# Start addresses of the on-chip tensors moved by 64 bytes in a three-stage decoder layer on one core

## The chip, the core and the metric

The kernel runs on one core of one Trainium2 chip. The metric is the device time in microseconds (us) of one execution. The core has a matrix engine (TensorE, PE in the rows; its weight loads are PEld), a vector engine (VectorE, DVE), an activation engine (ScalarE, ACT), GpSimd (POOL) and a queue of transfers (SyncE, SP). They share the on-chip memory SBUF, 128 partitions in which every tensor of the kernel has a start address; a tensor's address is the same in all partitions.

## The reference

One decoder layer in float32 on `x` of 16 x 256 x 512:

```
x = x + A(layernorm(x))            # time mixing, K, V, R projections to 1024, exp, two cumulative sums, sigmoid(R) * A/B, projection back to 512
x = x + X(layernorm(x), ctx, fside)# cross attention: softmax((Q K^T + fside)/sqrt(32)) V, output projection
x = x + F(layernorm(x))            # sigmoid(r) * (relu(k)^2 @ Wv), r and k from shifted mixes of x
```

## The kernel before, in words

The 4096 rows are handled in 8 tiles of two sequences (512 rows). Three passes run one after the other over the 8 tiles: `attention_pass`, `cross_pass`, `ffn_pass`. Each engine has its own instruction list, written by hand; semaphores tie them together.

Every float32 product is made of three matmuls, because each operand is split into a high and a rest part (`_hi`, `_lo`): high x high, high x rest, rest x high. The helper `three` (lines 80 to 82) issues them for one bank; the output products do the same in a loop of their own (lines 398, 1124, 1674). Each matmul loads a 128x128 block of weights (the **stationary** operand) and then streams 512 or 256 columns (the **moving** operand). In the profile's rows the moving operand's name stands first: `bank<-a_xu_hi,a_wk_hi` moves `xu_hi` past a block of `wk_hi`.

In the attention pass a tile has 8 chunks of the inner width 1024. Per chunk PE does 12 matmuls each for k, v and r (`project`) and 12 for the output of the chunk two back (`output`); in chunks 3 to 6 it also turns a quarter of the next tile (4 short transposes, `turn`). The turned and normalised input is held in two pairs of buffers: even tiles use `xt_hi`, `xt_lo`, odd tiles use `xu_hi`, `xu_lo`. `project` of a chunk waits until VectorE has finished with the bank of the chunk before; VectorE handles one chunk after another, plus statistics in chunk 0 and the residual of the tile before in chunk 1.

In the cross pass a tile has 48 query matmuls (`m`, `xt`), 48 score matmuls of 256 columns (`q` stationary, turned context `ct` moving), 48 context matmuls of 256 columns (`cx` stationary, turned probabilities `pt` moving) and 48 output matmuls (`pc` stationary, `l` moving). In the ffn pass a tile has 48 matmuls each for receptance (`mixed_r` stationary, `wr` moving), key (`wk` stationary, `mixed_k` moving) and value (`k` stationary, `wv` moving).

**Where the tensors lie.** `Shared` allocates one large area, `slots`, which starts at byte 16512, a multiple of 128; every tensor in it starts at a multiple of 8192 behind that. The other tensors are allocated on top of it, one after the other, by the function `sb` of each pass. Before each, `even` adds a pad of 32 bytes if that is needed to start at a multiple of 64. The first tensor that a pass allocates starts at byte 152640, which is 64 past a multiple of 128, and since the large ones are multiples of 128 long, so do nearly all that follow. Start addresses modulo 128, as the allocator gives them:

| pass | tensors | before | after |
|---|---|---|---|
| all | everything in `slots` (weights of all passes, `a_xt`, `b_xt`, `b_m`, `b_l`, `b_q`, `c_mixed_r`, `c_wr/wk/wv`), `ident_sb`, `xin`, `xres`, `k_or_row` | 0 | 0 |
| attention | `wo`, `xu`, `bo`, `trem`, `mask`, `ss`, `y` | 64 | 0 |
| attention | `eu`, `euv`, `yy`, `ee`, `sv` | 0 | 0 |
| cross | `ct`, `pt` (high and rest) | 64 | 64 |
| cross | `cx`, `pc` (high and rest), `fs`, `pr` | 64 | 0 |
| ffn | `mixed_k`, `gate`, `grec`, `ka`, `k` | 64 | 0 |
| attention, cross | small ones (`col`, `nbr`, `negw`, `rq`, `nb`, ...) | multiples of 64 | multiples of 32 |

So PE meets these pairs of offsets before (moving, stationary): 0 and 0 in even attention tiles, in the query and in the receptance; 64 and 0 in odd attention tiles, in the scores and in the key; 0 and 64 in the cross output and in the value; 64 and 64 in the attention output and in the context product.

Of the kernel before, what the change touches and what calls it, by code (L numbers as in the profile page):

```python
# [14 lines left out]
F32 = mybir.dt.float32  # L15
# [5 lines left out]
P = 128  # L21
B, T, C = 16, 256, 512
# [12 lines left out]
LN_SHIFT = 21  # L35
TABLES = "natural_log_exp_and_others"
LAG = 2
HALF = 32

def wait(eng, sem, value):
# [65 lines left out]
class Shared:  # L107
# [70 lines left out]
        self.ffn_in = ctx.enter_context(nc.semaphore("ffn_in"))  # L178
        self.x2_in = ctx.enter_context(nc.semaphore("x2_in"))

    def even(self, ctx, name):

        if -(-self.nc.sbuf_base // HALF) % 2:
            ctx.enter_context(self.nc.sbuf_tensor(name, [P, HALF // 4], F32))

    def slot(self, name, dt, j, n=1):

# [4 lines left out]
def attention_pass(nc, sh, x, w_kvr, wo_t, cols, bo_b, trem, scanmask, ident, x1, cross):  # L192
# [2 lines left out]

    with ExitStack() as ctx:
        def sb(name, shape, dt=F32):
            sh.even(ctx, "a_before_" + name)
            return ctx.enter_context(nc.sbuf_tensor("a_" + name, shape, dt))

        def sem(name):
# [3 lines left out]
        w_hi = {m: sh.slot(f"a_w{m}_hi", F32R, 2 * j, 2) for j, m in enumerate(WM)}  # L205
        w_lo = {m: sh.slot(f"a_w{m}_lo", F32R, 6 + 2 * j, 2) for j, m in enumerate(WM)}
        w_raw = {m: sh.slot(f"a_w{m}_raw", F32, 6 + 2 * j, 2) for j, m in enumerate(WM)}
        sh.even(ctx, "a_before_wo")
        wo_base = -(-nc.sbuf_base // HALF) * HALF
        sb("wo", [P, 2, HC, C])  # L210
        wo_hi = nc.alloc_sbuf_tensor_at("a_wo_hi", [P, HC, C], F32R, offset=wo_base)
        wo_lo = nc.alloc_sbuf_tensor_at("a_wo_lo", [P, HC, C], F32R, offset=wo_base + HC * C * 4)
        wo_raw = nc.alloc_sbuf_tensor_at("a_wo_raw", [P, HC, C], F32, offset=wo_base + HC * C * 4)

        xin, xres, id_sb, stats, mv, rstd, half, eps = (
            sh.xin, sh.xres, sh.id_sb, sh.stats, sh.mv, sh.rstd, sh.half, sh.eps)
        xt_hi = (sh.slot("a_xt_hi", F32R, 12), sb("xu_hi", [P, KC, N], F32R))
        xt_lo = (sh.slot("a_xt_lo", F32R, 13), sb("xu_lo", [P, KC, N], F32R))
        bo_sb, trem_sb, mask_sb = sb("bo", [P, C]), sb("trem", [P, T]), sb("mask", [P, BT * (T + 1)])
        col = sb("col", [P, 5, HC])  # L220
# [658 lines left out]
def cross_pass(nc, sh, x1, ctx_in, ctx_t, fside, x2, ffn):  # L879
# [8 lines left out]

    with ExitStack() as ctx:
        def sb(name, shape, dt=F32):  # L890
            sh.even(ctx, "b_before_" + name)
            return ctx.enter_context(nc.sbuf_tensor("b_" + name, shape, dt))

        def sem(name):
# [7 lines left out]
        ct, cx = sh.slot("b_ct", F32, 8), sh.slot("b_cx", F32, 9)  # L902
        out_row, id_sb, xin, xres, stats, mv, rstd, half, eps = (
            sh.out_row, sh.id_sb, sh.xin, sh.xres, sh.stats, sh.mv, sh.rstd, sh.half, sh.eps)
        qb, rk_row, bqk = sh.qb, sh.rk_row, sh.bqk
        row_product = sb("row_product", [P, C])
        q_hi, q_lo = sh.slot("b_q_hi", F32R, 12), sh.slot("b_q_lo", F32R, 13)
        ct_hi, ct_lo = sb("ct_hi", [P, KC, N], F32R), sb("ct_lo", [P, KC, N], F32R)
        cx_hi, cx_lo = sb("cx_hi", [P, SUB, C], F32R), sb("cx_lo", [P, SUB, C], F32R)
        fs, pr = sb("fs", [P, SUB, T]), sb("pr", [P, SUB, T])  # L910
        pt_hi, pt_lo = sb("pt_hi", [P, BT, 2 * T], F32R), sb("pt_lo", [P, BT, 2 * T], F32R)
# [644 lines left out]
def ffn_pass(nc, sh, x2, x3):  # L1556
# [3 lines left out]

    with ExitStack() as ctx:  # L1561
        def sb(name, shape, dt=F32):
            sh.even(ctx, "c_before_" + name)
            return ctx.enter_context(nc.sbuf_tensor("c_" + name, shape, dt))

        def sem(name):
# [6 lines left out]
            sh.mu_sb, sh.id_sb, sh.xin, sh.xres, sh.stats, sh.mv, sh.rstd, sh.half, sh.eps)  # L1573
        xt, diff, mixed = sh.xt, sh.diff, sh.mixed
        m_hi = {"r": sh.mr_hi, "k": sb("mixed_k_hi", [P, KC, N], F32R)}
        m_lo = {"r": sh.mr_lo, "k": sb("mixed_k_lo", [P, KC, N], F32R)}
        gate, grec = sb("gate", [P, SUB, C]), sb("grec", [P, SUB, C])
        ka = sb("ka", [P, 2, N])
        k_hi, k_lo = sb("k_hi", [P, KC, N], F32R), sb("k_lo", [P, KC, N], F32R)
# [331 lines left out]
def decoder(nc, a, out):  # L1911

    x1 = nc.dram_tensor("x_after_attention", (B, T, C), F32, kind="Internal").ap()
    x2 = nc.dram_tensor("x_after_cross", (B, T, C), F32, kind="Internal").ap()
    with ExitStack() as ctx:
        sh = Shared(nc, ctx)
        attention_pass(nc, sh, a["x"], {m: a["w_" + m] for m in "kvr"}, a["wo_t"], a["cols"], a["bo_b"], a["trem"],
                       a["scanmask"], a["ident"], x1,
                       dict(wq=a["xwq"], wk=a["xwk"], wv=a["xwv"], wo=a["xwo"], biases=a["xbias"], bo=a["xbo_b"]))
        cross_pass(nc, sh, x1, a["ctx"], a["ctx_t"], a["fside"], x2,  # L1920
                   dict(r=a["fr"], k=a["fk"], v=a["fv"], mu=a["mu"]))
        ffn_pass(nc, sh, x2, out)
# [60 lines left out]
```

## Time and profile before

| | before |
|---|---|
| median of 3 runs | 1392.02 us (1391.82 to 1393.67) |
| profiled execution, its own time | 1394.05 us |
| span in that profile | 1392.1 us |
| PE busy | 1341.4 us, 96% |
| DVE busy | 1095.7 us, 79% |
| ACT busy | 812.4 us, 58% |
| POOL busy | 633.6 us, 46% |
| mean DMA share | q1, 22.9% of 16 engines |
| granted TensorE clock, mean | 0.994 |

The profile's times run from the first instruction. About 0 to 60 us the weights arrive; the attention pass lasts until about 760 us, the cross pass until about 1100 us and the ffn pass until the end. Matmuls overlap in the records: the time between the starts of two is shorter than the duration shown of one, so the distance from start to start, the pitch, is what a matmul costs.

### The profile page before, as it was taken

Reading aid. Unit: us, or ns where it says so; the run is one execution under the profiler, and the core shown is the slowest. Engines: PE = TensorE matmul, PEld = TensorE weight load, DVE = VectorE, ACT = ScalarE, POOL = GpSimd, SP = SyncE. Lnnn points to the kernel's source line nnn. Section 1 sums busy time; section 2 is a strip of 40 time slices with the busy share of each in tenths; the row PEclk is TensorE's granted clock in tenths of the full one; section 3 lists DMA queues with packets and bytes.
Section 4 is the critical chain, followed back from the end, with each engine's and each line's share of the span. In section 5 each row is a group of like instructions: output and inputs, shape, how many; then the busy total and the mean of one; then the engine's idle time right before and its main releaser. Section 6 shows DMA issues by size and latency. Waiting matters only on the chain. (4 is left out here: it accounts for less than half of the span.)

```text
span 1392.1 us, 19348 instructions
## 1 busy us (share of the span) xinstructions
PE 1341.4 (96%) x6330; PEld 1101.0 (79%) x6330; DVE 1095.7 (79%) x1782; ACT 812.4 (58%) x1555; POOL 633.6 (46%) x558
## 2 busy tenths in 40 slices
PE   5899999999999999999999989999999899999998
PEld 4777788887888878888886878888888778888886
DVE  6999989889898898998988865656554677777764
ACT  5865666656656565666566454444446276666664
POOL 4664344443443434434345444433446455555551
PEclk9999999999999999999999999999999999999999
DMA  9000101001001010010140454433342212222212
GB/s 348 6 31 1 61 31 61 1 31 60 30 15 45 31 60 0 30 60 0 51 169 1 166 227 167 154 140 136 132 162 107 91 61 91 90 90 90 91 61 91
DMA packets 54539, 113.92 MB, mean 82 GB/s; under 512 B 2768, under 2 KB 7120, under 8 KB 52560
## 3 DMA queue, kind: packets, MB, share of 16 engines
q1 hardware_dynamic: 54480, 113.22, 22.9%
q8 instruction: 26, 0.43, 0.1%
q14 instruction: 33, 0.27, 0.1%
HBM read 88.05 MB, written 25.17 MB: 81 GB/s over the span
## 5 line engine op out<-in xcount | busy, mean ns | idle before, releaser
L815 POOL TENSOR_TENSOR a_ss<-a_ss,a_eu 128x512 f32<-128x512 f32 x64 | 82.5, 1289 | 282.1 <-DVE a_ss L627 282.1
L609 DVE SCALAR_TENSOR_TENSOR bank<-bank,k_or_row 128x510 f32<-128x510 f32 x192 | 132.2, 688 | 57.5 <-ACT k_or_row L491 54.4
L820 POOL TENSOR_TENSOR a_sv<-a_sv,a_euv 128x512 f32<-128x512 f32 x64 | 82.7, 1292 | 119.2 <-DVE a_sv L644 119.2
L491 ACT ACTIVATE k_or_row<-bank 128x512 f32<-128x512 f32 x192 | 113.8, 593 | 18.0 <-PE bank L82 14.1
L511 ACT ACTIVATE bank<-bank,a_nbr 128x510 f32<-128x510 f32 x64 | 42.2, 660 | 115.7 <-DVE bank L609 115.7
L398 PE MATMUL bank<-a_wo_hi,a_y_hi 128*128 128x512 f32 x256 | 103.3, 403 | 0.0
L398 PE MATMUL bank<-a_wo_hi,a_y_lo 128*128 128x512 f32 x256 | 100.2, 391 | 0.0
L398 PE MATMUL bank<-a_wo_lo,a_y_hi 128*128 128x512 f32 x256 | 100.1, 391 | 0.0
L1507 POOL TENSOR_TENSOR b_cx_lo<-b_cx,b_cx_hi 128x512 fp32r<-128x512 f32 x32 | 40.8, 1303 | 123.9 <-ACT b_cx_hi L1201 123.9
L824 POOL TENSOR_TENSOR a_y_lo<-a_yy,a_y_hi 128x512 fp32r<-128x512 f32 x64 | 85.9, 1342 | 2.0 <-ACT a_y_hi L534 2.0
L523 ACT ACTIVATE bank<-a_ss 128x512 f32<-128x512 f32 x64 | 38.5, 602 | 74.9 <-DVE a_ss L650 74.9
L627 DVE TENSOR_TENSOR_SCAN a_ss<-a_mask,a_ee 128x514 f32<-128x514 f32 x64 | 78.6, 1229 | 2.2
L644 DVE TENSOR_TENSOR_SCAN a_sv<-a_mask,a_ee 128x514 f32<-128x514 f32 x64 | 78.6, 1229 | 2.2
L1878 POOL TENSOR_TENSOR c_diff<-c_xt 128x512 f32<-128x512 f32 x28 | 33.2, 1186 | 82.7 <-ACT c_xt L1712 82.7
L1883 POOL TENSOR_TENSOR c_mixed_k_lo<-c_mixed_k,c_mixed_k_hi 128x512 fp32r<-128x512 f32 x32 | 53.3, 1695 | 26.8 <-ACT c_mixed_k_hi L1718 26.8
L506 ACT ACTIVATE a_ee<-a_ee,a_col 128x512 f32<-128x512 f32 x64 | 46.4, 725 | 27.8 <-DVE a_ee L615 27.3
L1309 DVE TENSOR_TENSOR b_pc_lo<-bank,b_pc_hi 128x512 fp32r<-128x512 f32 x32 | 22.1, 690 | 51.3 <-ACT b_pc_hi L1223 51.3
L1223 ACT ACTIVATE b_pc_hi<-bank 128x512 fp32r<-128x512 f32 x32 | 19.1, 597 | 71.1 <-PE bank L82 71.1
L1502 POOL TENSOR_TENSOR b_ct_lo<-b_ct,b_ct_hi 128x512 fp32r<-128x512 f32 x32 | 41.3, 1311 | 36.5 <-ACT b_ct_hi L1196 36.5
L398 PEld LDWEIGHTS bank<-a_wo_hi,a_y_lo 128*128 128x128 f32 x256 | 48.1, 188 | 10.6
L398 PEld LDWEIGHTS bank<-a_wo_lo,a_y_hi 128*128 128x128 f32 x256 | 48.2, 188 | 10.0 <-issue 0.5
L398 PEld LDWEIGHTS bank<-a_wo_hi,a_y_hi 128*128 128x128 f32 x256 | 48.1, 188 | 9.9 <-issue 0.5
(244 smaller groups left out, 4735.9 us busy)
## 6 DMA issues: line engine op xcount, KB each, us to landing
xres<-in_x SPq DMA_DIRECT2D x8, 1024.0 KB, 5.4
x_after_attention<-xres SPq DMA_DIRECT2D x8, 1024.0 KB, 4.3
xin<-x_after_attention SPq DMA_DIRECT2D x8, 1024.0 KB, 5.5
b_ct<-in_ctx_t SPq DMA_DIRECT2D x8, 1024.0 KB, 6.3
b_cx<-in_ctx SPq DMA_DIRECT2D x8, 1024.0 KB, 7.9
xres<-x_after_attention SPq DMA_DIRECT2D x8, 1024.0 KB, 5.7
x_after_cross<-xres SPq DMA_DIRECT2D x8, 1024.0 KB, 4.4
xin<-x_after_cross SPq DMA_DIRECT2D x8, 1024.0 KB, 5.5
```

Source lines behind the costliest of these rows:

```text
L398: last = te.matmul(acc[s][:, :], a[:, c % 2, t], b[:, c, :], start=(c == 0 and a is y_hi and b is wo_hi), stop=(c == HC - 1 and a is y_lo))
L491: sc.activation(u3[:, :, 1:], ps[m][:, :, :], ACT.Copy, scale=MIX[m]).then_inc(left[m], 1)
L506: sc.activation(ee3[:, :, 1:], ee3[:, :, 1:], ACT.Exp, bias=col[:, 1, c:c + 1]).then_inc(e_exp, 1)
L511: sc.activation(ps["r"][:, :, 0:T - 1], ps["r"][:, :, 0:T - 1], ACT.Exp, bias=nbr[:, c:c + 1], scale=-1.0).then_inc(r_exp, 1)
L609: ve.scalar_tensor_tensor(out=ps[m][:, :, 0:T - 1], in0=ps[m][:, :, 1:T], scalar=1.0 - MIX[m], in1=u3[:, :, 0:T - 1], op0=ALU.mult, op1=AL ...
L627: ve.tensor_tensor_scan(ss[:, :], mask_sb[:, :], ee[:, :], 0.0, ALU.mult, ALU.add).then_inc(s_scan, 1)
L644: ve.tensor_tensor_scan(sv[:, :], mask_sb[:, :], ee[:, :], 0.0, ALU.mult, ALU.add).then_inc(sv_scan, 1)
L815: gp.tensor_tensor(ss3[:, :, 0:T], ss3[:, :, 0:T], eu[:, :, :], ALU.add).then_inc(b_done, 1)
L820: gp.tensor_tensor(sv3[:, :, 0:T], sv3[:, :, 0:T], euv[:, :, :], ALU.add).then_inc(a_done, 1)
L824: gp.tensor_tensor(y_lo[:, c % 2, :], flat(yy), y_hi[:, c % 2, :].bitcast(F32), ALU.subtract).then_inc(ylo_done, 1)
L1502: gp.tensor_tensor(ct_lo[:, k, :], ct[:, k, :], ct_hi[:, k, :].bitcast(F32), ALU.subtract).then_inc(ctlo_done, 1)
L1883: gp.tensor_tensor(m_lo[m][:, k, :], mixed[m][:, k, :], m_hi[m][:, k, :].bitcast(F32), ALU.subtract).then_inc(mlo_done[m], 1)
```

## The change

The function `even`, which padded every tensor to a multiple of 64, gives way to `at`, which pads only tensors of 256 or more elements, to a given offset from a multiple of 128: 0 for all, but 64 (`LINE // 2`) for the tensors whose names begin with `ct` or `pt` in the cross pass. Smaller tensors get no pad and so start at the next multiple of 32. Compared engine by engine, the two programs have the same instructions in the same order with the same waits; only the line numbers differ. What differs is the addresses in the table above.

```diff
--- before.py
+++ after.py
@@ -35,7 +35,7 @@
 LN_SHIFT = 21
 TABLES = "natural_log_exp_and_others"
 LAG = 2
-HALF = 32
+LINE = 128
 
 
 def wait(eng, sem, value):
@@ -178,10 +178,11 @@
         self.ffn_in = ctx.enter_context(nc.semaphore("ffn_in"))
         self.x2_in = ctx.enter_context(nc.semaphore("x2_in"))
 
-    def even(self, ctx, name):
-
-        if -(-self.nc.sbuf_base // HALF) % 2:
-            ctx.enter_context(self.nc.sbuf_tensor(name, [P, HALF // 4], F32))
+    def at(self, ctx, name, offset):
+
+        short = (offset - -(-self.nc.sbuf_base // 32) * 32) % LINE
+        if short:
+            ctx.enter_context(self.nc.sbuf_tensor(name, [P, short // 4], F32))
 
     def slot(self, name, dt, j, n=1):
 
@@ -195,7 +196,8 @@
 
     with ExitStack() as ctx:
         def sb(name, shape, dt=F32):
-            sh.even(ctx, "a_before_" + name)
+            if math.prod(shape[1:]) >= T:
+                sh.at(ctx, "a_before_" + name, 0)
             return ctx.enter_context(nc.sbuf_tensor("a_" + name, shape, dt))
 
         def sem(name):
@@ -205,8 +207,8 @@
         w_hi = {m: sh.slot(f"a_w{m}_hi", F32R, 2 * j, 2) for j, m in enumerate(WM)}
         w_lo = {m: sh.slot(f"a_w{m}_lo", F32R, 6 + 2 * j, 2) for j, m in enumerate(WM)}
         w_raw = {m: sh.slot(f"a_w{m}_raw", F32, 6 + 2 * j, 2) for j, m in enumerate(WM)}
-        sh.even(ctx, "a_before_wo")
-        wo_base = -(-nc.sbuf_base // HALF) * HALF
+        sh.at(ctx, "a_before_wo", 0)
+        wo_base = -(-nc.sbuf_base // 32) * 32
         sb("wo", [P, 2, HC, C])
         wo_hi = nc.alloc_sbuf_tensor_at("a_wo_hi", [P, HC, C], F32R, offset=wo_base)
         wo_lo = nc.alloc_sbuf_tensor_at("a_wo_lo", [P, HC, C], F32R, offset=wo_base + HC * C * 4)
@@ -888,7 +890,8 @@
 
     with ExitStack() as ctx:
         def sb(name, shape, dt=F32):
-            sh.even(ctx, "b_before_" + name)
+            if math.prod(shape[1:]) >= T:
+                sh.at(ctx, "b_before_" + name, LINE // 2 if name[:2] in ("ct", "pt") else 0)
             return ctx.enter_context(nc.sbuf_tensor("b_" + name, shape, dt))
 
         def sem(name):
@@ -1560,7 +1563,8 @@
 
     with ExitStack() as ctx:
         def sb(name, shape, dt=F32):
-            sh.even(ctx, "c_before_" + name)
+            if math.prod(shape[1:]) >= T:
+                sh.at(ctx, "c_before_" + name, 0)
             return ctx.enter_context(nc.sbuf_tensor("c_" + name, shape, dt))
 
         def sem(name):
```

## Rows read from the trace of the kernel before

**Rows 1.** The page, part 1: busy us, share of the span, instructions.

```profile
PE 1341.4 (96%) x6330; PEld 1101.0 (79%) x6330; DVE 1095.7 (79%) x1782; ACT 812.4 (58%) x1555; POOL 633.6 (46%) x558
```

**Rows 2.** Groups of matmuls by line and form: busy us, mean ns of one, idle before.

```profile
L81 PE MATMUL bank<-a_xu_lo,a_wv_hi 128*128 128x512 f32 x128 | 50.6, 396 | 0.0
...
L81 PE MATMUL bank<-c_mixed_k_lo,c_wk_hi 128*128 128x512 f32 x128 | 50.5, 394 | 0.0
...
L81 PE MATMUL bank<-c_wr_lo,c_mixed_r_hi 128*128 128x512 f32 x128 | 49.8, 389 | 0.0
...
L81 PE MATMUL bank<-a_xt_lo,a_wv_hi 128*128 128x512 f32 x128 | 49.8, 389 | 0.0
...
L80 PE MATMUL bank<-b_pt_hi,b_cx_hi 128*128 128x256 f32 x128 | 37.5, 293 | 8.8 <-DVE b_q_lo L1317 7.3 <-DVE b_pt_lo L1309 1.4
```

**Rows 3.** Timeline of PE, an even attention tile, chunk 0: start us, us, instruction.

```profile
204.75 0.39 PE L80 MATMUL bank<-a_xt_hi,a_wk_hi 128*128 128x512 f32 x1
...
207.51 0.39 PE L80 MATMUL bank<-a_xt_hi,a_wv_hi 128*128 128x512 f32 x1
...
212.95 0.39 PE L398 MATMUL bank<-a_wo_hi,a_y_hi 128*128 128x512 f32 x1
...
215.68 0.39 PE L80 MATMUL bank<-a_xt_hi,a_wk_hi 128*128 128x512 f32 x1
```

**Rows 4.** Timeline of PE, an odd attention tile, chunk 0 to chunk 1.

```profile
477.38 0.40 PE L80 MATMUL bank<-a_xu_hi,a_wk_hi 128*128 128x512 f32 x1
...
488.53 0.40 PE L80 MATMUL bank<-a_xu_hi,a_wk_hi 128*128 128x512 f32 x1
```

**Rows 5.** Timeline of PE: chunk 4 and next tile, tiles 5 and 6.

```profile
523.73 0.40 PE L80 MATMUL bank<-a_xu_hi,a_wk_hi 128*128 128x512 f32 x1
...
569.65 0.39 PE L80 MATMUL bank<-a_xt_hi,a_wk_hi 128*128 128x512 f32 x1
...
614.47 0.39 PE L80 MATMUL bank<-a_xt_hi,a_wk_hi 128*128 128x512 f32 x1
...
659.68 0.40 PE L80 MATMUL bank<-a_xu_hi,a_wk_hi 128*128 128x512 f32 x1
```

**Rows 6.** Timeline of DVE, tile 4: L609 after idle time, in brackets its releaser.

```profile
391.21 0.70 DVE L609 SCALAR_TENSOR_TENSOR bank<-bank,k_or_row 128x510 f32<-128x510 f32 x1 [1.19 <-ACT k_or_row L491]
...
425.68 0.70 DVE L609 SCALAR_TENSOR_TENSOR bank<-bank,k_or_row 128x510 f32<-128x510 f32 x1 [1.19 <-ACT k_or_row L491]
```

**Rows 7.** Waits of PE from 80 to 755 us: total, times, longest.

```profile
PE bank L363 <- DVE a_yy L666: 3.2, 8, 0.4
PE bank L80 <- DVE a_ee L639: 2.6, 6, 0.8
```

**Rows 8.** Timeline of PE, cross pass: context product, then scores.

```profile
947.72 0.28 PE L80 MATMUL bank<-b_pt_hi,b_cx_hi 128*128 128x256 f32 x1
...
949.03 0.29 PE L82 MATMUL bank<-b_pt_hi,b_cx_lo 128*128 128x256 f32 x1
...
961.10 0.28 PE L81 MATMUL bank<-b_ct_lo,b_q_hi 128*128 128x256 f32 x1
...
965.97 0.28 PE L82 MATMUL bank<-b_ct_hi,b_q_lo 128*128 128x256 f32 x1
```

**Rows 9.** Timeline of PE, ffn pass: a key chunk, then the value product.

```profile
1304.65 0.39 PE L81 MATMUL bank<-c_mixed_k_lo,c_wk_hi 128*128 128x512 f32 x1
...
1306.75 0.39 PE L81 MATMUL bank<-c_mixed_k_lo,c_wk_hi 128*128 128x512 f32 x1
...
1307.89 0.40 PE L1674 MATMUL bank<-c_wv_lo,c_k_hi 128*128 128x512 f32 x1
...
1318.43 0.40 PE L1674 MATMUL bank<-c_wv_hi,c_k_lo 128*128 128x512 f32 x1
```

**Rows 10.** The page, part 5: the two cumulative sums on DVE.

```profile
L627 DVE TENSOR_TENSOR_SCAN a_ss<-a_mask,a_ee 128x514 f32<-128x514 f32 x64 | 78.6, 1229 | 2.2
L644 DVE TENSOR_TENSOR_SCAN a_sv<-a_mask,a_ee 128x514 f32<-128x514 f32 x64 | 78.6, 1229 | 2.2
```

## The prediction

> **What bounds the kernel now.** I read the page first: PE is busy 96% of the span, the next engine 79% [rows 1], so a gain has to come out of PE's own time or out of the few waits on it. Then the groups of PE by line and form. The reader should compare matmuls of the same shape: moving `xt_lo` past `wv_hi` shows 389 ns, moving `xu_lo` past the same `wv_hi` shows 396 ns, `mixed_k_lo` past `wk_hi` 394, `wr_lo` past `mixed_r_hi` 389 [rows 2]. Same columns, same weights' shape, yet 7 ns apart. A duration includes overlap with the next matmul, so the cost is read from the timeline as distance from start to start.
>
> - Moving and stationary both at offset 0 (even attention tile, v and r): (212.95 - 207.51)/24 = 0.2267 us [rows 3].
> - Moving 64, stationary 0: the ffn key takes (1306.75 - 1304.65)/9 = 0.2333 us [rows 9]. An odd attention tile's chunk takes 488.53 - 477.38 = 11.15 us for 48 matmuls [rows 4]; an even tile's takes 215.68 - 204.75 = 10.93 us [rows 3]. The difference, 0.22 us over 36 projections, is 6 ns each.
> - Moving 0, stationary 64 (value): (1318.43 - 1307.89)/46 = 0.2291 us [rows 9].
> - Both 64 (attention output): (215.68 - 212.95)/12 = 0.2275 us, nearly as both 0 [rows 3].
> - 256 columns: both 64 (context product) (949.03 - 947.72)/11 = 0.1191 us; moving 64, stationary 0 (scores) (965.97 - 961.10)/43 = 0.1133 us [rows 8].
>
> So at 512 columns equal offsets are cheap and different ones dear, at 256 columns it is the other way round. After the change all 512-column pairs are 0 and 0, and both 256-column pairs are moving 64, stationary 0: each stands at the pair of offsets that is the cheaper in these rows.
>
> **What is on the path.** PE's gain counts only where PE sets the pace. In attention VectorE is without an idle row from 391.21 to 425.68, 34.5 us [rows 6], that is chunks 0 to 3 of tile 4, in which it also has the statistics and the residual; outside it waits about 1.19 us per chunk. At the end of that stretch PE waits for `yy` and `ee` [rows 7]. The waits are short, but they say that a faster PE would only wait longer there: in chunks 0 to 3 I take the gain as lost, but for the first product of chunk 0. The chunks 4 to 7 are PE's: they take 569.65 - 523.73 = 45.92 us in odd tile 5 and 659.68 - 614.47 = 45.21 us in even tile 6 with the same turns in them [rows 5].
>
> **The change part by part.** Instructions, their order and waits stay, so only durations can move. Against the profiled execution's own 1394.05 us (span 1392.1):
>
> 1. Attention, odd tiles 1, 3, 5. Chunks 4 to 7: 45.92 - 45.21 = 0.71 us, and 0.04 more for each of 4 seams, 0.87; chunk 0's first product 12 x 0.0066 = 0.08. That is 0.95 a tile, 2.85 for three.
> 2. Tile 7 prepares no next tile, so VectorE has no extra work and all 8 chunks count: 8 x (0.22 + 0.05) = 2.2 us.
> 3. Even tiles: only the seam, 4 x 4 x 0.04 = 0.65 us. Sum of attention 5.7.
> 4. Cross, context product: 8 x 48 = 384 matmuls, (0.1191 - 0.1133) = 5.8 ns each would be 2.2 us; I take 5 ns, 1.9 us, since starts are slower. PE waits here for `q_lo`, 7.3 us in all [rows 2], but that chain begins with the query and ends before the context product, so it does not eat this gain.
> 5. Cross, output: pairs go from 0/64 to 0/0, in pieces of 12 with a turn before each. By the settled pitches it is 384 x 2.4 ns = 0.9 us; with settling of 0.04 us in each of 32 pieces it is 0. I take 0.
> 6. Ffn. Key: 12 of the 48 run on from the receptance, 12 x 6.6 ns = 0.08; the other 36 come after turns, 36 x 6.6 = 0.24 less 0.12 for settling. Value: 46 x (0.2291 - 0.2267) = 0.11 less 0.04. That is 0.27 a tile, 2.2 us for 8. PE does not wait in the steady tiles.
> 7. Other engines' tensors: `ss` lies at 64 and `sv` at 0 and both sums take 1229 ns [rows 10], so I take 0. If small columns at multiples of 32 cost VectorE time, see below. Transfers land in tensors of the same rows and stay hidden behind the tile before; 0, and at the start of the kernel, where weights arrive, they bound nothing by address in any row; 0.
>
> Sum 5.7 + 1.9 + 2.2 = 9.8 us: 1394.05 - 9.8 = 1384.2 for the profiled execution, and 1392.02 - 9.8 = 1382.2 for the median, since a profiled one lies 2.0 us above it.
>
> Bounds of this case: if VectorE's stretch gives way too (4 odd tiles x 8 x 0.27 = 8.6, seams of even tiles 1.3) and cross and ffn give all (2.2 + 0.9 + 8 x 0.43 = 6.5), it is 16.4 us, 1375.6. If seams and settling eat more (attention 3 x 0.6 + 1.8, cross 1.0, ffn 1.0), it is 5.6 us, 1386.4. Its own range is 1377.5 to 1387.
>
> **The rivals.**
>
> *The offset is not the cause* (chance 0.20). [...] For it: nothing in the rows excludes it. [...] Then all pitches stay, and the time is 1392.0, within 1391 to 1393. [...]
>
> *VectorE becomes slower* (0.05), the other side. The small per-partition columns (`negw`, `col`, `nbr`) lose their multiple of 64. VectorE runs some 17 instructions a chunk; in the 3.2 chunks of each of 7 stretches where it sets the pace that is about 380. At 26 ns more each the 9.8 us are used up (9.8/380), at 50 ns the kernel takes 1392.0 - 9.8 + 19 = 1401. No row shows an effect of address on it [rows 10], but the small columns' is not tested.
>
> *Only the attention follows* (0.06): at 256 columns the pitch depends on something else and the ffn's pieces never settle. Then 5.7 us, 1386.3, still faster.
>
> **How the numbers follow.** Forecast as worked out, with its bounds: 0.69. Offset not the cause: 0.20. Only attention: 0.06. VectorE slower: 0.05. A measurement of this kernel can tell about 0.2%, 2.8 us, from no change. Faster by more than that: 0.69 + 0.06 = 0.75. Within: 0.20 less 0.01. Slower: 0.05 and that 0.01, for what I haven't thought of. The no-change case holds 0.20, so the range has to reach it: 1377.5 to 1392.5.
>
> **What would show it.** In the profile of the changed kernel: `xu` groups of L80 to L82 at 389 ns instead of 396; an odd tile's plain chunk 10.9 instead of 11.15 us; the key at 0.227 instead of 0.233, the value at 0.227 instead of 0.229; the context product at 0.114 instead of 0.119 us; VectorE's stretch in attention still 34.5 us, with PE's waits for `yy` and `ee` grown by some 0.5 us per odd tile. [...] If the pitches fall and the time doesn't, VectorE holds more of attention than chunks 0 to 3. If durations of VectorE rise, the small columns matter.

## The result, and the profile after

The changed kernel takes 1389.09 us (median of 10 runs, 1386.32 to 1390.22), the kernel before 1393.30 us in the runs beside it: ratio 0.9969, 95% interval 0.9960 to 0.9977. It is faster by 4.2 us, where 9.8 were forecast. The two profiled executions show spans of 1392.1 and 1387.3 us, 4.8 us apart.

The page of the changed kernel, part 1:

```profile
PE 1331.0 (96%) x6330; PEld 1099.2 (79%) x6330; DVE 1096.5 (79%) x1782; ACT 813.1 (59%) x1555; POOL 634.9 (46%) x558
```

PE has 10.4 us less busy time than in [rows 1], and only about half of it shows in the span: the pitches (the distance from the start of one matmul to that of the next) fell, and the time followed only in part. The groups of PE by form, which answer to [rows 2]:

```profile
L81 PE MATMUL bank<-a_xt_lo,a_wv_hi 128*128 128x512 f32 x128 | 50.4, 394 | 0.0
...
L81 PE MATMUL bank<-c_mixed_k_lo,c_wk_hi 128*128 128x512 f32 x128 | 49.9, 390 | 0.0
...
L81 PE MATMUL bank<-a_xu_lo,a_wv_hi 128*128 128x512 f32 x128 | 49.8, 389 | 0.0
L82 PE MATMUL bank<-c_wr_hi,c_mixed_r_lo 128*128 128x512 f32 x128 | 49.8, 389 | 0.0
...
L80 PE MATMUL bank<-b_pt_hi,b_cx_hi 128*128 128x256 f32 x128 | 37.2, 290 | 8.9 <-DVE b_q_lo L1320 7.5 <-DVE b_pt_lo L1312 1.4
```

`xu` fell from 396 to 389, the key from 394 to 390. But `xt_lo` past `wv_hi`, whose addresses did not move, rose from 389 to 394. That is tile 0 and not the addresses: from 42.3 to 45.2 us, right behind 2.04 us in which PE waited, the granted clock was 0.50, and three of the 128 matmuls of this group took 452, 628 and 628 ns there, 541 ns too much, which is 4.2 ns of the mean. From 60 us on the mean is 390. The kernel before has such a stretch too, about 38 to 40 us, also at 0.50, under another product. One of the three:

```profile
43.15 0.63 PE L81 MATMUL bank<-a_xt_lo,a_wv_hi 128*128 128x512 f32 x1
```

The waits of PE from 200 to 650 us, changed kernel:

```profile
PE bank L80 <- DVE a_ee L641: 4.3, 7, 0.9
PE bank L365 <- DVE a_yy L668: 2.6, 5, 0.5
```

The same stretch of the kernel before:

```profile
PE bank L363 <- DVE a_yy L666: 2.1, 5, 0.4
PE bank L80 <- DVE a_ee L639: 0.9, 3, 0.3
```

So in this stretch PE waited 3.9 us more, where its matmuls had become cheaper. Timeline of PE, changed kernel: first matmul of tiles 4 and 5, of chunk 4 of tile 5, and of tiles 6 and 7; then the first scores and the first receptance product:

```profile
386.71 0.39 PE L80 MATMUL bank<-a_xt_hi,a_wk_hi 128*128 128x512 f32 x1
...
477.52 0.39 PE L80 MATMUL bank<-a_xu_hi,a_wk_hi 128*128 128x512 f32 x1
...
524.17 0.39 PE L80 MATMUL bank<-a_xu_hi,a_wk_hi 128*128 128x512 f32 x1
...
569.36 0.39 PE L80 MATMUL bank<-a_xt_hi,a_wk_hi 128*128 128x512 f32 x1
...
660.19 0.39 PE L80 MATMUL bank<-a_xu_hi,a_wk_hi 128*128 128x512 f32 x1
...
799.98 0.28 PE L80 MATMUL bank<-b_ct_hi,b_q_hi 128*128 128x256 f32 x1
...
1103.43 0.39 PE L80 MATMUL bank<-c_wr_hi,c_mixed_r_hi 128*128 128x512 f32 x1
```

The same three boundaries in the kernel before:

```profile
387.37 0.39 PE L80 MATMUL bank<-a_xt_hi,a_wk_hi 128*128 128x512 f32 x1
...
800.76 0.28 PE L80 MATMUL bank<-b_ct_hi,b_q_hi 128*128 128x256 f32 x1
...
1105.74 0.39 PE L80 MATMUL bank<-c_wr_hi,c_mixed_r_hi 128*128 128x512 f32 x1
```

Up to the first scores the change gained 0.8 us, from there to the first receptance product 304.98 - 303.45 = 1.5 us, from there to the end of the span 286.36 - 283.87 = 2.5 us. (Of the 1.5 us only some 0.7 are the addresses'; the part on why the prediction was wrong shows it.) Inside attention the pair of tiles 4 and 5 took 569.65 - 387.37 = 182.28 us before [rows 5] and 569.36 - 386.71 = 182.65 us after. Even tile 6 took 90.03 us before [rows 5] and 90.83 after; odd tile 5 took 92.27 [rows 4, 5] and 91.84. Nothing was gained in such a pair, though every matmul of the odd tile is cheaper.

What holds the pace can be read off one chunk with a turn, tile 4, chunk 4 of the changed kernel. VectorE:

```profile
435.42 0.68 DVE L652 SCALAR_TENSOR_TENSOR a_ss<-bank,a_ss 128x512 f32<-128x512 f32 x1
437.29 0.70 DVE L611 SCALAR_TENSOR_TENSOR bank<-bank,k_or_row 128x510 f32<-128x510 f32 x1 [1.19 <-ACT k_or_row L493]
...
446.85 0.68 DVE L652 SCALAR_TENSOR_TENSOR a_ss<-bank,a_ss 128x512 f32<-128x512 f32 x1
448.72 0.70 DVE L611 SCALAR_TENSOR_TENSOR bank<-bank,k_or_row 128x510 f32<-128x510 f32 x1 [1.19 <-ACT k_or_row L493]
```

ScalarE at the same place:

```profile
436.13 0.60 ACT L525 ACTIVATE bank<-a_ss 128x512 f32<-128x512 f32 x1 [1.36 <-DVE a_ss L652]
436.67 0.59 ACT L493 ACTIVATE k_or_row<-bank 128x512 f32<-128x512 f32 x1
```

VectorE ends `denominator` (L652), ScalarE takes its logarithm (L525, 0.60 us) and, next in its list, copies the next chunk's product (L493, 0.59 us), and only then VectorE goes on. Its idle 1.19 us is the sum of these two instructions. It is a link of a ring of VectorE and ScalarE (a loop of instructions that wait for each other from chunk to chunk), 448.72 - 437.29 = 11.43 us around, and no slack at all. PE has no part in it here: its last matmul of the product that ScalarE copies at 448.10 starts at 446.28. All 192 of these copies, from the page, part 5, before and after; behind the second bar stands ScalarE's idle time ahead of them:

```profile
L491 ACT ACTIVATE k_or_row<-bank 128x512 f32<-128x512 f32 x192 | 113.8, 593 | 18.0 <-PE bank L82 14.1
```

```profile
L493 ACT ACTIVATE k_or_row<-bank 128x512 f32<-128x512 f32 x192 | 113.9, 593 | 7.2 <-PE bank L82 1.9
```

Before, 14.1 us of these waits were for PE, 8.8 us of them in tile 7 and most others in the last chunks of odd tiles and the first of even ones; after, 1.9 us are, and none in tiles 1 to 6. VectorE's idle rows of over 0.3 us in tiles 1 to 6 add up to 44.8 us before and 44.9 us after, nearly all of them 1.19 us long.

### The profile page after: what moved, and what is told of

Same layout as the page of the kernel before. It is cut to its first block and busy times, and to the rows that moved or that the text cites. A ratio compares the mean times of both kernels' runs of the same rounds, so it can differ in the third digit from the quotient of the medians.

```text
span 1387.3 us, 19348 instructions
## 1 busy us (share of the span) xinstructions
PE 1331.0 (96%) x6330; PEld 1099.2 (79%) x6330; DVE 1096.5 (79%) x1782; ACT 813.1 (59%) x1555; POOL 634.9 (46%) x558
## 5 line engine op out<-in xcount | busy, mean ns | idle before, releaser
L611 DVE SCALAR_TENSOR_TENSOR bank<-bank,k_or_row 128x510 f32<-128x510 f32 x192 | 132.9, 692 | 56.8 <-ACT k_or_row L493 53.7
L493 ACT ACTIVATE k_or_row<-bank 128x512 f32<-128x512 f32 x192 | 113.9, 593 | 7.2 <-PE bank L82 1.9
L513 ACT ACTIVATE bank<-bank,a_nbr 128x510 f32<-128x510 f32 x64 | 42.3, 661 | 122.4 <-DVE bank L611 122.4
L525 ACT ACTIVATE bank<-a_ss 128x512 f32<-128x512 f32 x64 | 38.7, 604 | 74.5 <-DVE a_ss L652 74.5
L508 ACT ACTIVATE a_ee<-a_ee,a_col 128x512 f32<-128x512 f32 x64 | 46.6, 727 | 30.4 <-DVE a_ee L617 30.4
L400 PEld LDWEIGHTS bank<-a_wo_hi,a_y_lo 128*128 128x128 f32 x256 | 48.0, 188 | 10.4
L80 PE MATMUL bank<-a_xu_hi,a_wv_hi 128*128 128x512 f32 x128 | 50.6, 396 | 5.3 <-DVE a_ee L641 5.3
```

Of the source, the lines that this page charges most:

```text
L80: pe.matmul(out, ah, bh, start=(j == 0), stop=False)
L400: last = te.matmul(acc[s][:, :], a[:, c % 2, t], b[:, c, :], start=(c == 0 and a is y_hi and b is wo_hi), stop=(c == HC - 1 and a is y_lo))
L493: sc.activation(u3[:, :, 1:], ps[m][:, :, :], ACT.Copy, scale=MIX[m]).then_inc(left[m], 1)
L611: ve.scalar_tensor_tensor(out=ps[m][:, :, 0:T - 1], in0=ps[m][:, :, 1:T], scalar=1.0 - MIX[m], in1=u3[:, :, 0:T - 1], op0=ALU.mult, op1=AL ...
```

## The experiments

Theory A: that ring sets the pace of attention's tiles 1 to 6, so cheaper matmuls end as waits. Theory B: the prediction's, chunks 4 to 7 belong to PE.
### One pass at a time

`e1` has the new addresses in the attention pass, `e2` in the other two. The edit, here of `e1`, puts the old pad back for the cross pass (and likewise for ffn):

```diff
-            if math.prod(shape[1:]) >= T:
-                sh.at(ctx, "b_before_" + name, LINE // 2 if name[:2] in ("ct", "pt") else 0)
+            sh.even(ctx, "b_before_" + name)
```

> The new start addresses in the attention pass alone; cross and ffn tensors stay where the kernel before has them. Theory A (in the attention pass a ring of VectorE and ScalarE sets the pace of tiles 1 to 6, and its 1.19 us idle per chunk is a link of the ring, no slack): the matmul pitch of the odd tiles falls from 0.2333 to 0.2267 us as in the changed kernel, yet the pass ends only about 0.8 us earlier, ratio to before 0.999 to 1.000. Theory B (the prediction's: chunks 4 to 7 and tile 7 belong to the matrix engine): 5.7 us less, ratio 0.996.

Measured: 1392.38 us beside 1393.72 for the kernel before, ratio 0.9991 (0.9982 to 1.0000). In its profile a pair of tiles takes 568.96 - 386.31 = 182.65 us, a plain chunk 10.88.

> The new start addresses in the cross and ffn passes alone. Theory A: these two give the whole measured gain, about 1.5 and 2.5 us, ratio about 0.997, the same as the whole change. Theory B: 4.1 us less of 9.8, also 0.997; so this run tells whether the parts add up, and e1 tells the theories apart.

Measured: 1390.58 us, ratio 0.9977 (0.9968 to 0.9986). The parts, 1.3 and 3.1 us, add up to the whole's 4.2 within their intervals. Attention gives a quarter of what B had (5.7), near A's 0.8; even the upper end of its interval, 2.5 us, is below half of B's.

### The ring made shorter by leaving work out

Both kernels leave out most of two clips: they touch 16 of 512 columns each.

```diff
-                ve.tensor_scalar(eu[:, :, :], eu[:, :, :], CLIP_LO, CLIP_HI, ALU.max, ALU.min).then_inc(eu_clip, 1)
+                ve.tensor_scalar(eu[:, :, 0:8], eu[:, :, 0:8], CLIP_LO, CLIP_HI, ALU.max, ALU.min).then_inc(eu_clip, 1)
-                ve.tensor_scalar(ee3[:, :, 1:], ee3[:, :, 1:], CLIP_LO, CLIP_HI, ALU.max, ALU.min).then_inc(e_clip, 1)
+                ve.tensor_scalar(ee3[:, :, 1:9], ee3[:, :, 1:9], CLIP_LO, CLIP_HI, ALU.max, ALU.min).then_inc(e_clip, 1)
```

> Leaves out part of the computation: the two clips of a chunk on VectorE touch 16 of 512 columns each, so VectorE has about 0.7 us less in each chunk of the attention pass; addresses as before. Theory A: the ring is shorter by about 0.6 us a chunk, so the matrix engine sets the pace of more chunks; even tiles gain least (already near 10.93 a plain chunk), the waits at the chunks 2 and 3 shrink: tiles 1 to 6 become 2 to 4 us shorter in all each pair, 1382 to 1388. Theory B: VectorE had slack outside chunks 0 to 3, so only those shrink, by about 0.6 us x 3 in each tile up to the 0.6 to 1.7 us of wait there, 1385 to 1388.

> The same part of the computation left out (clips on 16 of 512 columns), with the new addresses. Theory A: with the ring lightened the cheaper matmuls now count in full: plain chunks 10.88, chunks with a turn about 11.36 instead of 11.43; against the lightened kernel with the old addresses 8 to 11 us less in all (4 of cross and ffn, 4 to 7 of attention, where the unlightened pair differs by 0.8). Theory B: the lightening changes the gain little, 4 to 6 us less than the lightened old one. Theory C (the attention's gain was eaten by VectorE instructions that became 5 ns longer at the new addresses, whatever the ring): the difference in attention stays 0.8 us, 4.5 in all.

Measured: old addresses 1382.88 us (ratio 0.9928), new addresses 1371.51 us (0.9843): 11.4 us apart, where the unlightened kernels are 4.2 apart. B had 4 to 6, C 4.5; both fall. A had 8 to 11, a little too low. Timeline of PE, old addresses, lightened: first matmul of tiles 4, 5 and 6, and the same with new addresses:

```profile
379.35 0.39 PE L80 MATMUL bank<-a_xt_hi,a_wk_hi 128*128 128x512 f32 x1
...
468.69 0.40 PE L80 MATMUL bank<-a_xu_hi,a_wk_hi 128*128 128x512 f32 x1
...
559.64 0.39 PE L80 MATMUL bank<-a_xt_hi,a_wk_hi 128*128 128x512 f32 x1
```

```profile
376.05 0.39 PE L80 MATMUL bank<-a_xt_hi,a_wk_hi 128*128 128x512 f32 x1
...
465.02 0.39 PE L80 MATMUL bank<-a_xu_hi,a_wk_hi 128*128 128x512 f32 x1
...
554.00 0.39 PE L80 MATMUL bank<-a_xt_hi,a_wk_hi 128*128 128x512 f32 x1
```

The pair takes 180.29 us with the old and 177.95 us with the new addresses. Once the ring is shorter than PE's chunk, the odd tile's 1.97 us and the even tile's 0.37 us are real. VectorE's idle rows are no longer all 1.19 us there: in tiles 1 to 6 many of them are 1.3 to 2.2 us, since now ScalarE and VectorE wait for PE.

### The difference of the start addresses

Each of these gives the named tensors a place modulo 256 (or 512) in the cross and ffn passes; `e5`:

```diff
-                sh.at(ctx, "b_before_" + name, LINE // 2 if name[:2] in ("ct", "pt") else 0)
+                sh.at(ctx, "b_before_" + name, {'ct': 0, 'cx': 128, 'pt': 0, 'pc': 0}.get(name[:2], 128), 256)
-                sh.at(ctx, "c_before_" + name, 0)
+                sh.at(ctx, "c_before_" + name, {'mi': 0, 'k_': 0}.get(name[:2], 128), 256)
```

`e6` has ct 160, cx 128, pt 160, pc 96, mixed_k 160, k 96; `e7` ct 64, cx 128, pt 64, all others 128; `e16`, modulo 512, ct 64, cx 128, pt 64, pc, mixed_k and k 384.

> Start address of the moving operand less that of the stationary one, modulo 256, is set to 128 in the cross scores, context and output and in the ffn key and value; the attention pass and the query and receptance stay at difference 0. Theory D (only the place modulo 128 counts, as the prediction had it): difference 128 is difference 0, so key, value and output stay at 0.227 us and the products of 256 columns are at 0.120. Theory E (the difference modulo 256 counts; so far 0 gives 0.2267, 64 gives 0.2291, 192 gives 0.2333 at 512 columns, and 0.120, 0.1175, 0.1133 to 0.1153 at 256): a value of its own, between those of 64 and 192: about 0.231 and 0.1165.

> The same differences set to 32. Theory D: what counts is the 64-byte half in which a read starts; 160 and 96 modulo 256 are both 32 modulo 64, so key and value might differ from each other (160 lies in the lower half of a 128-byte line as 128 does: 0.227; 96 in the upper: 0.229). Theory E: the difference alone counts, so key, value and output have one pitch between those of 0 and 64, about 0.228, and scores and context one pitch of about 0.119.

> The changed kernel with the difference of start addresses, modulo 512, at 256 in the ffn key and value (cross output already is), and at 448 in the scores and the context product. If a multiple of 256 is what makes a pair of 512 columns cheap, key and value stay at 0.2267 us; if only difference 0 does, they rise as at 128 (0.231 to 0.235). At 448 the scores should show 0.1133 in some tiles and 0.1178 in others as in the kernel before, and the context product too.

The value product (48 matmuls on end) tells it best: from its 13th to its 47th start are 34 pitches. Timeline of PE in the changed kernel, in `e5`, in `e6` and in `e16`:

```profile
1306.55 0.39 PE L1678 MATMUL bank<-c_wv_hi,c_k_hi 128*128 128x512 f32 x1
...
1314.26 0.39 PE L1678 MATMUL bank<-c_wv_lo,c_k_hi 128*128 128x512 f32 x1
```

```profile
1308.90 0.39 PE L1678 MATMUL bank<-c_wv_hi,c_k_hi 128*128 128x512 f32 x1
...
1316.81 0.39 PE L1678 MATMUL bank<-c_wv_lo,c_k_hi 128*128 128x512 f32 x1
```

```profile
1307.89 0.40 PE L1678 MATMUL bank<-c_wv_hi,c_k_hi 128*128 128x512 f32 x1
...
1315.83 0.40 PE L1678 MATMUL bank<-c_wv_lo,c_k_hi 128*128 128x512 f32 x1
```

```profile
1305.38 0.39 PE L1678 MATMUL bank<-c_wv_hi,c_k_hi 128*128 128x512 f32 x1
...
1313.08 0.39 PE L1678 MATMUL bank<-c_wv_lo,c_k_hi 128*128 128x512 f32 x1
```

That is 0.2268 us at difference 0, 0.2326 at 128, 0.2335 at 32 and 0.2265 at 256; at 64, in the kernel before, the same 34 pitches of this tile give 0.2290 (0.2291 by [rows 9], which has 46 of them). Theory D falls: at 128 both operands start at multiples of 128 and the pitch is dear. What makes a pair of 512 columns cheap in these runs is a difference that is a multiple of 256. That it is the difference and not the place of one operand shows in the pairs that reach the same difference from other places: at 32 the key (160 and 128 modulo 256) and the value (128 and 96) both show 0.233 us, at 256 (modulo 512) the key (384 and 128) and the value (128 and 384) both settle at 0.227. The sizes that E gave for 128 and 32 were wrong (0.231 and 0.228). `e5`, `e6` and `e16` took 1392.88, 1392.05 and 1388.19 us in one run each, beside 1393.71 for the first two and 1394.17 for the last. One run tells little; the traces tell more: from the first receptance product to the end of the span `e5` takes 287.1 us and `e6` 287.5, more than the kernel before (286.4), and `e16` 283.8, as the changed kernel.

> The changed kernel with scores and context at difference 192 (turned context and turned probabilities at 64 modulo 256, the operand they meet at 128), all else at difference 0. Theory E: the scores go back from 0.1175 to 0.1133 to 0.1153 us and the context product goes there too: 768 matmuls x 2 to 4 ns = 1.7 to 3 us less than the changed kernel, about 1387. Theory D: the same pitches as in the changed kernel, 1389.

Measured: 1389.01 us, ratio 0.9969 (0.9957 to 0.9982), no different from the changed kernel's. E's forecast for it, 1.7 to 3 us less, was wrong: a few of the 24 pieces of the context product settled at 0.1133 us (4, where the changed kernel has 2), the others at 0.1178, and the scores stayed at 0.1178 in all full runs, and so they did at difference 448 in `e16`. Scores have two settled pitches, not one. Timeline of PE in the kernel before, two tiles, the first and the last of 13 rest products that lie 12 x 3 = 36 matmuls apart:

```profile
885.81 0.28 PE L81 MATMUL bank<-b_ct_lo,b_q_hi 128*128 128x256 f32 x1
...
889.89 0.28 PE L81 MATMUL bank<-b_ct_lo,b_q_hi 128*128 128x256 f32 x1
...
923.64 0.28 PE L81 MATMUL bank<-b_ct_lo,b_q_hi 128*128 128x256 f32 x1
...
927.88 0.28 PE L81 MATMUL bank<-b_ct_lo,b_q_hi 128*128 128x256 f32 x1
```

The same addresses give 4.08/36 = 0.1133 us in one tile and 4.24/36 = 0.1178 in the other. Of the 8 tiles before, 4 had the cheap one, of the changed kernel's none. So the scores became dearer by 0.2 us in each of four tiles (48 x 4.5 ns). It costs nothing. Timeline of PE in the kernel before: the first scores of the cheap tile and the start of the second half of its queries, the same of the dear tile, and the next first scores:

```profile
884.92 0.37 PE L80 MATMUL bank<-b_ct_hi,b_q_hi 128*128 128x256 f32 x1
...
896.96 0.50 PE L80 MATMUL bank<-b_xt_hi,b_m_hi 128*128 128x512 f32 x1
...
922.74 0.36 PE L80 MATMUL bank<-b_ct_hi,b_q_hi 128*128 128x256 f32 x1
...
934.77 0.50 PE L80 MATMUL bank<-b_xt_hi,b_m_hi 128*128 128x512 f32 x1
...
960.55 0.37 PE L80 MATMUL bank<-b_ct_hi,b_q_hi 128*128 128x256 f32 x1
```

The second half of the queries starts 12.04 and 12.03 us behind the first scores, and the tiles take 37.82 and 37.81 us: the 0.2 us that the cheap scores save are lost before that point, in the turns between the halves of the queries. What holds them there stays open. In the other old-address traces 5, 2 and all 7 of the seven full runs of scores are cheap (`e1`, `e3`, `e15`), and their tiles take 37.8 us all the same.

### The ring made shorter with all work done

`e9` moves the clip of `eu` from VectorE to GpSimd in every tile, `e13`, `e14` and `e15` from tile 1 on:

```diff
+            def clip_own(g):
+                pool.wait_ge(eu_exp, g + 1)
+                gp.tensor_tensor(scr[:, :], eps[:, 0:1], eps[:, 0:1], ALU.add)
+                gp.tensor_scalar(eu[:, :, :], eu[:, :, :], CLIP_LO, CLIP_HI, ALU.max, ALU.min).then_inc(eu_clip, 1)
...
+                    if not is_first(i):
+                        clip_own(g)
                     below(g)
                     above(g)
```

(VectorE's `weigh_own` then waits for `eu_clip`; the one-column addition into a new tensor `scr` only takes the wait.)

> The changed kernel with nothing left out, but the clip of the current exponentials (eu) moved from VectorE to GpSimd, which has time left in the attention pass. Theory A (VectorE's and ScalarE's ring sets the pace): the ring is 0.33 us a chunk shorter, plain chunks stay 10.88 with PE as their limit, chunks 3 to 6 fall from 11.43 to 11.37 and the waits in chunks 1 to 3 shrink by about 1 us a tile: 6 to 9 us less than the changed kernel, about 1381 to 1383. Theory B: only the stretch of chunks 0 to 3 gains, 0.33 x 3 x 6 = 6 us at most. If the two engines get in each other's way at the memory, the sums on VectorE grow and the gain is smaller.

Measured: 1389.19 us, ratio 0.9966 (0.9952 to 0.9980): no gain over the changed kernel, where A had 6 to 9 us. But tiles 2, 4 and 6 took 89.0 us each instead of 90.8; it was tile 0 that went from 94.7 to 103.0 us, since GpSimd, which takes 2.0 us for one clip, also splits the weights there.

> Nothing left out. The changed kernel with the clip of eu on GpSimd from tile 1 on (in tile 0 GpSimd splits weights, and the clip stays on VectorE). Theory A (the ring of VectorE and ScalarE sets the attention's pace once it is longer than the matrix engine's chunk): tiles 2 to 6 at 88.97 us as with the clip moved in every tile, tile 0 at 94.7 again: attention 10 to 13 us shorter than in the changed kernel, 1376 to 1379, the fastest so far with all work done.

Measured: 1379.43 us, ratio 0.9895 (0.9880 to 0.9910), 14.7 us below the kernel before with the reference's whole computation, and 0.4 us above A's range. In its trace tiles 2 to 6 take 89.0 to 89.4 us, tile 0 again 94.7.

> Nothing left out. The same with the cross pass's addresses of the run at difference 192, where the span was 1.1 us shorter: 0.3 to 1 us below the run before, within what can be told.

Measured: 1378.87 us, ratio 0.9893 (0.9878 to 0.9908), the fastest with all work done, though not told apart from `e13`.

> Nothing left out. The kernel before, old addresses, with the clip of eu moved in the same way. Theory A: its attention is bound by PE in nearly all chunks (even tiles 89.3, odd 90.95), and against it the new addresses now give their full 10 to 12 us, as between the two lightened kernels: 1387 to 1389. Theory F (the clip's 0.33 us is too little to free the ring): both pairs differ by 4 to 5 us as the unchanged kernels do.

Measured: 1390.91 us, ratio 0.9980 (0.9971 to 0.9989), 11.5 us above `e13`. Theory F falls. A's 1387 to 1389 was 2 us too low. One thing in this pair is not clean: the new tensor `scr` pushed `y` 64 bytes on, so in `e15` the attention output has difference 192 instead of 256, and its plain even chunk takes 10.98 us instead of 10.93. Timeline of PE, `e15`, tile 4, chunks 0 and 1, and tiles 5 and 6:

```profile
386.58 0.40 PE L80 MATMUL bank<-a_xt_hi,a_wk_hi 128*128 128x512 f32 x1
...
397.56 0.39 PE L80 MATMUL bank<-a_xt_hi,a_wk_hi 128*128 128x512 f32 x1
...
476.22 0.39 PE L80 MATMUL bank<-a_xu_hi,a_wk_hi 128*128 128x512 f32 x1
...
567.57 0.39 PE L80 MATMUL bank<-a_xt_hi,a_wk_hi 128*128 128x512 f32 x1
```

Over 64 chunks these 0.05 us are at most 3.2 us, so at least 8 of the 11.5 us are the change's. The pair of tiles takes 567.57 - 386.58 = 180.99 us here and 178.31 in `e13`, where the kernels with the clip in place have 182.28 and 182.65. The lightened pair has no such flaw.

## Why the prediction was right or wrong

**The pitches of 512 columns, right.** Where a run of matmuls is long enough to settle, they went to 0.227 us, as forecast: a plain odd chunk from 11.15 to 10.88 us, the value from 0.2290 to 0.2268 us. The key's pieces of 12 behind turns went from 0.2333 to between 0.2267 and 0.2313 us, since they settle only at their end. The rival that the offset is not the cause, whose 0.20 was an estimate and rests on no row, fell with them: between the two programs nothing differs but start addresses, and `xu_lo` past `wv_hi` went from 396 to 389 ns. The seam at the attention output went away, as the plain even chunk shows, 10.88 instead of 10.93. The reason was only half right: not the place modulo 128 counts but the difference of the pair, modulo 256. The change brought all pairs of 512 columns to differences of 0 or 256, since `slots` and the tensors that meet it all lie at 128 modulo 256 then.

**Ffn, right.** 2.2 us forecast, 2.5 measured; a tile of it went from 34.86 to 34.57 us. The last tile gained more than the others, since its value product had 0.233 us before and not 0.229.

**Cross, mis-sized.** 1.9 us forecast for the context product (term 4). The pass gained 1.5 in these two traces, but its first tile, which has 1.0 of that, takes 45.3 to 46.4 us in the traces with the old cross addresses and 45.2 to 46.6 in those with the new ones, so this is not the addresses' doing. The six tiles behind it take 224.95 to 225.06 us with the old and 224.38 to 224.53 with the new addresses (`e9` alone has 225.05 with the new ones): the change is worth 0.4 to 0.7 us there, 0.1 us a tile. The term took 5 ns for each context matmul. It got 2.2 at most: the settled pitch went from 0.1200 (the piece in [rows 8] averages 0.1191) to 0.1178, where 0.114 was expected. That 0.1133 was read from one tile of scores [rows 8], and the scores have two settled pitches.

**Attention, wrong, and this is the step that failed.** The prediction says of VectorE: "outside it waits about 1.19 us per chunk", and "The chunks 4 to 7 are PE's". The row was right and its reading wrong. The wait of 1.19 us is ScalarE's logarithm and copy, in the ring, and it is there before and after alike. The ring needs 11.43 us in a chunk with a turn; PE needed 11.59 in an odd tile and 11.41 to 11.44 in an even one. So in odd tiles PE was the slower by 0.16 us, in even ones the two were level. The late chunks did get shorter: chunks 4 to 7 of tile 5 took 569.36 - 524.17 = 45.19 us instead of 45.92. But the ring was behind after chunks 0 to 3, so this was waited for in the next tile: chunk 3 of an even tile went from 12.0 to 12.9 us. Even tiles grew by 0.8 to 0.9 us while odd ones shrank by 0.4 to 0.8, and tiles 1 to 6 together went from 548.97 to 549.57 us. 3.5 us of the forecast (terms 1 and 3) came out as nothing. Tile 7 was forecast at 2.2 us (term 2); its chunks did get 0.27 us shorter, but the bias product behind them now waits for `ee` 1.3 us instead of 0.4, which leaves 1.3 us. That wait, before and after:

```profile
PE bank L406 <- DVE a_ee L615: 0.4, 1, 0.4
```

```profile
PE bank L408 <- DVE a_ee L617: 1.3, 1, 1.3
```

The lightened pair and the moved clip show by test that the ring takes the gain: with the ring shortened the same addresses give 11.4 us. How the gain is handed on from tile to tile is read from the timelines. The measured 1389.09 us lies inside the recorded range only because that was widened for the no-change case; it is outside 1377.5 to 1387, the forecast's own.

**VectorE slower by the small columns, no.** Its instruction means in the attention pass differ by up to 6 ns between the two profiles, but that is a difference between executions: its most frequent instruction (L609 before, L611 after) takes 688 ns before and 692 after, but 689 in `e1`, with the attention addresses of the changed kernel, and 692 in `e15`, with the old ones.

## What to carry to other kernels

An idle time that has the same length in every round of a loop can be a link and no slack, as the 1.19 us were here (0.60 of the logarithm and 0.59 of the copy): add up what the other engine does in it before you count on it. Where the bottleneck engine has 96% and the next 79%, the next may still be in a ring that is level with it, and then a gain has to be taken on both: here addresses alone gave 4.2 us, a moved clip with old addresses about 3 in 1394 (`e15`, with its dearer attention output), and both 14.7. If operand addresses are padded, pad for the difference of the pair that meets in the array, and write down modulo what (here 256); one new tensor of a single column (`scr`) cost 0.05 us a chunk.

## What the runs showed of the hardware that I had not expected

A stream of loads and matmuls of 512 columns, three in turn over one bank, settles at a pitch that depends on the difference of the two start addresses in SBUF: 0.2265 to 0.2268 us at 0 (the changed kernel) and at 256 bytes (`e16`), 0.2290 at 64 (the kernel before), 0.2326 at 128 (`e5`), 0.2333 at 192 (the kernel before) and 0.2335 at 32 (`e6`). These are the value product's or, at 192, the key's; in `e15` the attention output, from other places, has 0.2333 at 192 too. At 64 there is a second pitch: the value product of the last tile, before which nothing is turned, keeps to 0.233 us in the kernel before and in `e1`, `e3` and `e15`, where the seven tiles ahead of it have 0.229. With 256 columns it is 0.1200 at 0 (context product of the kernel before), 0.1183 to 0.1200 at 128 (`e5`), 0.1167 at 32 (`e6`), and 0.1133 or 0.1178 at 64 and 192 (scores of the kernel before, context product of the changed kernel and of `e7`), where a run of matmuls keeps to one of the two from its start on; what chooses between them stays open. The moving operand 64 above the stationary one and 64 below it (192) do not cost the same at 512 columns, 0.2290 and 0.2333 us; why is open too.
